# Quadrant loads with their own semaphores for the first input slots of an eight-core conv chain

## The edit

Input slots 1 to 3 are loaded as four quadrants each. Quadrants 0 and 2 (`TURNED[0]` is 0) are issued first and count on `x_lead_in[k]`; quadrants 1 and 3 follow and count on `x_rest_in[k]`. Slot 0 is still one load, on `x_lead_in[0]`. GpSimd's and ScalarE's first copies wait for the lead of slot k + 1, VectorE's for the rest of slot k, and for slot 0 for that slot alone. TensorE waits for both of its own slot. The unused splitting by columns (`SPLIT = 1`) goes.

```diff
-        def wait_x_near(engine, k):
-            if k < 2:
-                for part in range(SPLIT):
-                    engine.wait_ge(x_first_in[part], 32)
-            else:
-                ...
+        def wait_x_lead(engine, k):
+            engine.wait_ge(x_lead_in[k], 32 if k else 16)
+
+        def wait_x_rest(engine, k):
+            if k:
+                engine.wait_ge(x_rest_in[k], 32)
+            else:
+                wait_x_lead(engine, 0)
...
-            for part in range(SPLIT):
-                for k in range(2):
-                    cols = first_columns(part)
-                    sp.dma_start(near(0, k)[:, :, cols], x[k, 0, :, :, cols]).then_inc(x_first_in[part], 16)
-            sp.dma_start(small_sb[:, :], small).then_inc(small_in, 16)
-            for k in range(2, COPIED + 1):
-                load_near(k)
+            sp.dma_start(near(0, 0), x[0, 0]).then_inc(x_lead_in[0], 16)
+            for k in range(1, COPIED + 1):
+                for q in (quad(TURNED[0]), quad(2 + TURNED[0])):
+                    sp.dma_start(near(0, k)[q, :, :], x[k, 0, q]).then_inc(x_lead_in[k], 16)
+                for q in (quad(1 - TURNED[0]), quad(3 - TURNED[0])):
+                    sp.dma_start(near(0, k)[q, :, :], x[k, 0, q]).then_inc(x_rest_in[k], 16)
+                if k == 1:
+                    sp.dma_start(small_sb[:, :], small).then_inc(small_in, 16)
             load_far(COPIED)
             load_weights(1)
...
             def first_far(k):              # GpSimd; ScalarE the same with quad(2 + TURNED[0])
-                wait_x_near(pool, k + 1)
+                wait_x_lead(pool, k + 1)
                 q = quad(TURNED[0])
                 nc.gpsimd.tensor_copy(out=far(0, k)[q, :, :], in_=near(0, k + 1)[q, :, :]).then_inc(x_far_in[k], 4)
...
             def first_far(k):              # VectorE
-                wait_x_near(dve, k)
+                wait_x_rest(dve, k)
                 for q in (quad(1 - TURNED[0]), quad(3 - TURNED[0])):
                     nc.vector.tensor_copy(out=far(0, k)[q, :, :], in_=near(0, k)[q, :, :]).then_inc(x_far_in[k], 4)
```

More of the change, by code:

```diff
@@ L27 @@
 COPIED = 3
-SPLIT = 1
 FILLING = 15
@@ L142, in conv_kernel @@
         x_far_in = [sem(f"x_far_in{i}") for i in range(FAR[0])]
-        x_first_in = [sem(f"x_first_in{part}") for part in range(SPLIT)]
-        x_first_copied = [sem(f"x_first_copied{part}") for part in range(SPLIT)]
+        x_lead_in = [sem(f"x_lead_in{k}") for k in range(COPIED + 1)]
+        x_rest_in = [None] + [sem(f"x_rest_in{k}") for k in range(1, COPIED + 1)]
         zeros_made, padded = sem("zeros_made"), sem("padded")
@@ L189, in sums @@
             return ps[:, at:at + 2, :]
-        def first_columns(part):
-            bounds = [0] + [COLS * (p + 1) // SPLIT + 2 for p in range(SPLIT)]
-            return slice(bounds[part], bounds[part + 1])
         def wait_x_far(engine, k):
-            if k == 0:
-                for part in range(SPLIT):
-                    engine.wait_ge(x_first_copied[part], 4)
+            engine.wait_ge(x_far_in[k % FAR[0]], 16 * (k // FAR[0] + 1))
+        def wait_x_lead(engine, k):
[3 more added lines that the diff above has]
+                engine.wait_ge(x_rest_in[k], 32)
             else:
-                engine.wait_ge(x_far_in[k % FAR[0]], 16 * (k // FAR[0] + (1 if k % FAR[0] else 0)))
+                wait_x_lead(engine, 0)
         def wait_x_near(engine, k):
-            if k < 2:
-                for part in range(SPLIT):
-                    engine.wait_ge(x_first_in[part], 32)
-            else:
-                engine.wait_ge(x_near_in[k % NEAR[0]], 16 * (k // NEAR[0] + (1 if k % NEAR[0] > 1 else 0)))
+            if k > COPIED:
+                engine.wait_ge(x_near_in[k % NEAR[0]], 16 * (k // NEAR[0] + (1 if k % NEAR[0] > COPIED else 0)))
+            else:
+                wait_x_lead(engine, k)
+                wait_x_rest(engine, k)
         def quads_in(L, k):
@@ L346, in position, with wait_near @@
                 mm.then_inc(hidden_read, 1)
[L348 to L351, removed]
+            def wait_near(c, k):
+                if c == 0:
                     wait_x_near(pe, k)
@@ L354, in wait_near, with wait_far @@
                     pe.wait_ge(near_made[c], k + 1)
[L356 to L359, removed]
+            def wait_far(c, k):
+                if c == 0:
                     wait_x_far(pe, k)
@@ L395, in conv @@
                         if n == 0:
-                            (wait_far if t else wait_near)(c, k, end)
+                            (wait_far if t else wait_near)(c, k)
                         if step is None:
@@ L423, in _ @@
             pe.wait_ge(padded, 1)
-            for part in range(SPLIT):
-                conv(0, 0, 0, part * COLS // SPLIT, (part + 1) * COLS // SPLIT)
             for j, (c, k) in enumerate(JOBS[:-1]):
-                if j > 0:
-                    conv(j, c, k)
+                conv(j, c, k)
             for part in range(PARTS):
@@ L477, in _ @@
             quads_before = sums_before = None
-            for part in range(SPLIT):
-                first_part(part)
-            for k in range(1, COPIED):
+            for k in range(COPIED):
                 first_far(k)
@@ L557, in hand_on @@
                 nc.scalar.activation(far(L, k)[q, :, :], near(L, k + 1)[q, :, :], ACT.Copy).then_inc(quads_in(L, k), 16)
[L559 to L562, removed]
             def first_far(k):
-                wait_x_near(act, k + 1)
+                wait_x_lead(act, k + 1)
                 q = quad(2 + TURNED[0])
```

## The program it belongs to

```
for n in range(3):
    y = relu(conv3x3(x, w1[n]) + b1[n])
    x = conv3x3(y, w2[n]) + b2[n] + x
nd   = log(|c * rel| + 1) / (log(|c * pos| + 1) + EPS)     # rel: tril(row - column)
bias = relu(nd * W1 + b1) @ W2 + b2
return x + bias                                            # float32 throughout
```

## The kernel as it stood

| | before |
|---|---|
| median of 3 runs | 533.72 us (531.73 to 533.91) |
| profiled execution, its own time | 533.01 us |
| span of its slowest core (core 5) | 531.1 us |
| spans of the 8 cores | 526.8 to 531.1 us |
| PE busy | 514.1 us (97%) |
| POOL / ACT / DVE busy | 395.7 / 364.3 / 343.4 us |
| start of the first DVE copy into far 0, core 5 | 10.29 us |
| the same, core 4 | 8.31 us |

### Its profile

One profiled execution on the slowest core, in us unless ns is written; L12 is line 12 of the kernel. 1 busy time (PEld: TensorE's weight loads), 2 busy tenths in 40 slices (PEclk: granted clock), 3 DMA queues, 4 the chain that ended last, 5 costly groups with the idle time before them and its releaser, 6 DMA issues. The chain is left out here.

```text
span 531.1 us, 26314 instructions; the slowest of 8 cores (526.8 to 531.1 us)
## 1 busy us (share of the span) xinstructions
PE 514.1 (97%) x11920; PEld 310.1 (58%) x11920; DVE 343.4 (65%) x374; ACT 364.3 (69%) x434; POOL 395.7 (74%) x380
## 2 busy tenths in 40 slices
PE   6999999999999999999999999999999999999986
PEld 1345564444545555566666667777777777776543
DVE  2286776766766666676676677666676767866633
ACT  2667877676667667666766766676676676677672
POOL 2243497998788888888888888888888888886750
PEclk9898999999999999999999999999999999999989
DMA  7665532323133332323333232333211121111214
GB/s 216 203 210 172 172 93 92 121 84 98 73 117 123 123 121 82 107 70 111 123 121 121 83 109 70 107 123 122 81 45 43 42 63 43 44 64 62 61 49 175
DMA packets 16095, 54.99 MB, mean 104 GB/s; under 512 B 2192, under 2 KB 2960, under 8 KB 15984
## 3 DMA queue, kind: packets, MB, share of 16 engines
q1 hardware_dynamic: 15696, 52.85, 29.8%
q10 hardware_dynamic: 288, 0.46, 0.4%
HBM read 35.15 MB, written 18.16 MB: 100 GB/s over the span
## 5 line engine op out<-in xcount | busy, mean ns | idle before, releaser
L410 PE MATMUL ps<-near,w 64*32 64x256 f32 (+1 forms) x5144 | 472.7, 507 | 9.0 <-issue 3.6
L410 PE MATMUL ps<-far,w 64*32 64x256 f32 (+1 forms) x5144 | 470.2, 507 | 2.0 <-POOL far L447 1.3
L447 POOL COPY far<-near 32x1028 f32<-32x1028 f32 x299 | 320.7, 1073 | 99.1 <-ACT near L538 59.0
L410 PEld LDWEIGHTS ps<-near,w 64*32 64x32 f32 x5144 | 233.9, 107 | 101.8 <-issue 75.7
L410 PEld LDWEIGHTS ps<-far,w 64*32 64x32 f32 x5144 | 221.7, 106 | 93.8 <-issue 70.4
L538 ACT ACTIVATE near<-near 128x1024 f32<-128x1024 f32 x64 | 67.8, 1059 | 96.9 <-DVE near L643 96.9
L674 DVE SCALAR_TENSOR_TENSOR near<-ps,small_sb,far 128x512 f32<-128x512 f32 x128 | 93.1, 775 | 55.4 <-PE ps L410 55.3
L643 DVE TENSOR_TENSOR near<-ps,shared_sb 128x1024 f32<-128x1024 f32 x64 | 82.9, 1295 | 51.7 <-ACT shared_sb L528 32.7
L697 DVE TENSOR_REDUCE near_sums<-near 128x512 f32<-128x1024 f32 x64 | 80.0, 1250 | 6.8 <-DVE near L674 6.0
L674 DVE SCALAR_TENSOR_TENSOR far<-ps,final_bias,far 128x512 f32<-128x512 f32 (+1 forms) x66 | 45.4, 731 | 56.5 <-PE ps L410 56.5
L437 POOL TENSOR_TENSOR far_sums<-far 128x512 f32<-128x512 f32 x64 | 70.4, 1101 | 12.1 <-DMA far<-kept 1.9
(11 more groups left out here) (36 smaller groups left out, 86.0 us busy)
## 6 DMA issues: line engine op xcount, KB each, us to landing
near<-x SPq DMA_DIRECT2D x32, 514.0 KB, 4.8
out<-far SPq DMA_DIRECT2D x31, 514.0 KB, 3.6
far<-x SPq DMA_DIRECT2D x29, 514.0 KB, 3.6
far<-kept SPq DMA_DIRECT2D x10, 128.5 KB, 2.5
w<-weights SPq DMA_DIRECT2D x5, 192.0 KB, 7.6
kept<-near SPq DMA_DIRECT2D x14, 64.2 KB, 2.5
large_sb<-large SPq DMA_DIRECT2D x1, 527.0 KB, 6.9
kept<-near SPq DMA_DIRECT2D x3, 128.5 KB, 2.4
```

Of the source, the lines that this page charges most:

```text
L410: mm = pe.matmul(tile, w_sb[c][half(h), i, t, cut, :], src[half(h), f // 2, first:first + count], start=start and L < CONVS, stop=stop)
L447: nc.gpsimd.tensor_copy(out=far(L, k)[q, :, :], in_=near(L, k + 1)[q, :, :]).then_inc(quads_in(L, k), 16)
```

## Forecast, written ahead of the run

It took the pipeline as bound by when TensorE starts real work and at which clock it runs: 533.7 - 1.6 (earlier start) - 1.2 (clock) = 530.9 us, with 8 chances in 10 for 528.7 to 533.5 us.

## Measured

New time over old: 0.9971, so close to no change.

The changed kernel takes 532.17 us (median of 21 runs) where the kernel before, run beside it on the same chips, takes 533.20 us (21 runs). The ratio is 0.9971, 95% interval 0.9959 to 0.9984: faster by 0.29%, which is 1.5 us (0.9 to 2.2). Such a mean says more here than the slowest core does. A two-operand operation of DVE (VectorE) marks how far the pipeline has come; each core does 266 of them.

The account below looks back on a forecast made before the run.

Parts of the forecast that it names:

- first term: At the start, far matmuls begin sooner: 2.0 us on core 5, about 1.5 us on others; counted as 1.6 us.
- second term: After the start, TensorE's drop to the lower clock may stay out: worth 2.5 us on core 5, half counted, 1.2 us.
- Core 4 ending 4.0 us ahead of core 5: Kernel before, at the end: never-dropped core 4's lead over core 5, read as about the sum of both terms.
- The way to the other side: Quadrant loads' issue delays later loads; TensorE waits at third or fourth job, clock falls: near 536.5 us; slower 0.06.

## Afterwards

### Why the prediction was right, and which step of it missed

The forecast was 530.9 us, 2.8 us less than before, most likely faster by over 0.5%. The kernel became faster, but by 1.5 us (0.29%): the mechanism of the first term was right, the second term was sized at twice what the traces show, and the sum took every early microsecond to reach the end, which part of them did not. That the median of 532.17 us lay inside the range of 528.7 to 533.5 us owes something to the width of the range, as the kernel before lay inside it too, at 533.20 us.

The main cause of the gain is that the first staggered tile is complete sooner. The first matmuls that read it start at 9.46 us in the mean of the cores in place of 11.30 us. Two things do this together. VectorE's copies wait for slot 0 alone and start at 6.94 us in place of 9.11, and the copies of ScalarE and GpSimd wait for half of slot 1 and start at 8.16 and 8.23 us in place of 9.10 and 9.22. VectorE's two copies also take 1.41 us in place of 2.14, as GpSimd's copy no longer runs beside them. With the separate waits but slots loaded whole, the matmuls started at 10.3 to 10.7 us and the kernel took 0.9992 of before (0.9979 to 1.0006). With the quadrant loads but joint waits they started at 11.25 us and it took 1.0016 (0.9994 to 1.0039). Neither part alone makes a difference that is clear of the measurement; together they make 0.9971.

**The first term, 1.6 us for the earlier start, held.** It rested on the leading half of slot 1 landing about 1 us before the whole; the copy that waits for it starts 0.94 us sooner. On core 5, for which the forecast had 2.0 us, the matmuls went from 12.48 to 9.07 us, as slot 1 came sooner in that execution besides. At the start the term measured 1.84 us in the mean. But the lead does not simply arrive one for one. In the mean of the profiled cores it is 2.4 us at 26 us, where the clock has added to it, 1.9 us at 45 us, 1.96 us at 477 us and 0.9 us at VectorE's last operation; the core spans of all runs are 1.2 to 1.4 us shorter.

**The second term, 1.2 us for the clock, is the step that missed.** The forecast read from one core that a drop of TensorE's clock at 11 to 18 us costs 2.5 us, and counted half of it. For that core the price was about right: core 5 is 2.3 us behind core 7 at VectorE's third two-operand operation, though their far matmuls start at 12.48 and 12.54 us and only core 5 has the drop. But only cores 1 and 5 have it, core 1 for half as long, and in the mean of the cores the way from the first far matmuls to that operation is 14.8 us before and 14.2 us changed: the term was worth 0.6 us there. The drop did stay out of every core of the changed kernel. At the end nothing of it can be seen: with warming alone made longer, from 80 matmuls to 112, and no lower clock on any profiled core before 36 us, the kernel took 1.0000 of before (0.9979 to 1.0021). The lower clock comes back in the drain, the last 50 us. The time at it, until TensorE's last matmul, is 4.7 us in the kernel before and 3.8 us in the changed one, in the mean of the profiled executions: 1.3, 1.3 and 2.1 became 0, 0.4 and 3.4. With the longer warming it is 0, 1.3 and 3.8. Core 4 ending 4.0 us ahead of core 5 was one execution, and the slowest of eight cores is mostly another one each time.

What sets the slowest core is then often the drain. In the changed kernel's profiled execution cores 0 and 1 ended last, at 530.7 and 530.5 us, though at 475.5 us they were where the mean core was; a copy waited for the store of step 26, TensorE stood still for over 4 us, and its clock fell. With that copy moved to a slot that is free by then, the mean core span fell by 1.2 us in the changed kernel (measured in another set of runs) and by 0.9 us in the kernel before, and the distance between the two was 1.5 us, hardly other than the 1.2 to 1.5 us without that edit. So this stall costs both kernels about a microsecond; that the change in particular loses there is not shown.

**The way to the other side did not open where it was feared, but a small one opened later.** The forecast feared that twelve quadrant loads at 0.4 us of issue each would push near 3, far 3 and the weights back. They do take the queue longer, and on core 0 far 3 is issued at 7.28 us; but the copy that waits for the leading half of slot 3 starts at 12.68 us in the mean, where it was 13.02 with whole slots: the transfers and not their issues set the pace, as the DMA share of core 5 is 1.02 from 9 to 20 us. With quadrants and joint waits it starts at 13.67 us: the nine more loads have a price of 0.65 us, and readers that wait for the last quadrant pay it. At 37 to 40 us, though, TensorE stands still for 0.6 to 3.1 us on six of the eight cores of the changed kernel and on none of the kernel before, and by then the mean lead has gone from 2.4 to 1.9 us. With whole slots and separate waits one core of eight stood there, in a second execution none, with quadrants and joint waits one, with the late copy of the changed kernel moved as above four of six. A 16 KB packet of the queue that the profile calls "instruction" ends 1.4 to 1.6 us before each restart of the changed kernel, which fits code that is late behind the loads; that cause is read from the timing alone and was not tested.

### What to carry to other kernels

At a start bound by loads, ask of every first reader which part of which load it needs, and give that part its own semaphore and its place in the queue; here a load split under joint waits gave nothing, and separate waits on whole loads gave a third to a half of the earlier start. A lead won at the start is to be followed through the pipeline: here it went from 1.8 to 2.4 us, then to 1.9 over an idle time of TensorE near 37 us, and about 1.3 us reached the end. A clock drop read from one core of one execution is to be averaged over all cores (2.3 us on the worst core was 0.6 us in the mean), and a later stall may bring one of its own. Where the slowest of several cores counts, compare the means of all cores as well, and look at the drain for waits on stores.

### What the runs showed of the hardware

**Copies of VectorE and GpSimd hinder each other.** Core 0 of the kernel before, where both start together, then the changed one, where VectorE is alone (operation count: duration in ns min/median/max).

```profile
L704 DVE COPY far<-near x2: 685/1053/1421, 8.4 to 9.1; 32x1028 f32<-32x1028 f32 x2
```

```profile
L683 DVE COPY far<-near x6: 685/690/694, 5.9 to 12.3; 32x1028 f32<-32x1028 f32 x6
```

GpSimd's copy begins 0.11 us after the first of the two, which still takes 0.69 us; the second takes twice as long, 1.42 us. Apart from GpSimd's, the two take 1.41 us in place of 2.14. The Trainium skill says in "SBUF — State Buffer", section "SBUF: two separate sides", that VectorE in such a copy and GpSimd take turns at a pair of ports, one fully blocking the other. By that rule, the trace agrees: 1.42 us is one copy and a wait, not two copies at a lower rate.

**Two neighbouring cores in step slow each other's stores.** The steps of cores 0 and 1 of the changed kernel lie 0.5 us apart (each by its own start) and their stores take 5.0 and 4.6 us in the median, 100 to 480 us; the cores of the other pairs, 1.7 to 2.7 us apart, take 3.4 to 3.7. In the other profiled executions it is the same whatever the kernel: pairs within 0.6 us of each other have medians of 4.2 to 5.3 us, pairs over 1.2 us apart 3.4 to 4.2, with the few pairs in between at 3.5 to 4.8. The Trainium skill's "HBM Reference", section "Specifications (TRN2)", has the two cores of a pair share the bandwidth of their memory; the trace agrees as far as the neighbours go together, but the offset between the cores' own clocks is not in the trace, so that the stores meet is inferred from their length.
